# Tokenizer of a vision-tower kernel: the loads of x move from SyncE's queue to ScalarE's, in three pieces instead of two

## The chip, the core and the metric

One core of a Trainium2 chip runs the whole program. The metric is device time in microseconds (us) for one execution. The engines are TensorE (PE, with its weight loads as PEld), VectorE (DVE), ScalarE (ACT), GpSimd (POOL) and SyncE (SP), which here only begins DMAs. Each engine runs its own instruction list; they meet through semaphores, which an instruction raises when it ends and on which another engine waits.

## The reference

64 images of 64 channels and 64x64 pixels become 256 tokens each of 64 features, and these pass two transformer layers. Only the first part, the tokenizer, is touched by the change:

```python
x = features.reshape(b, c, h, s, w, s)                    # s = 4: patches of 4x4 pixels
reduce_feats = x.mean((3, 5)).reshape(b, c, hw).transpose(0, 2, 1)
unf = ...                                                 # the 16 pixels of each patch
q = _ln(reduce_feats, ln_q_w, ln_q_b) @ Wq.T
kv = _ln(unf, ln_kv_w, ln_kv_b) @ Wkv.T
attn = softmax(einsum('bhpd,bhpnd->bhpn', q * scale, k))  # over a patch's 16 pixels, 8 heads
aggre = einsum('bhpn,bhpnd->bhpd', attn, v)
return reduce_feats + aggre @ proj_w.T + proj_b
```

After it come attention, a routed feed-forward layer, a second attention of phase sums, and a feed-forward layer of 16 experts. These phases are the same code in both kernels.

## The kernel before

**Phases.** `program` loads constants and weights, then runs five phases one after another, with a barrier between them: tokenizer, attention, routed_ffn, holographic, experts. Each phase gives every engine its own instruction list.

**The tokenizer's tiling.** Two images make a pair: 2 x 64 channels on 128 partitions, 4096 pixels along the row, 2 MB. There are 32 pairs, and `tok_x` holds four of them (`NX` = 4 slots). A pair is cut into two halves of 2048 columns (1 MB each; `x_in[s][0]` and `x_in[s][1]` are the semaphores of the two halves of slot s) and into eight chunks of 512 columns (`NCH`).

**The steps.** `steps` runs 3 steps ahead of time, 4 written out, a hardware loop over i = 1 to 6 of four steps each, and 4 written out at the end. In step n the engines work on different pairs: the values of pair n, the keys of pair n+2, the statistics and queries of pair a = n+3, and the first sums of pair n+4. Within a step most lists count j = 0 to 7, one per chunk.

- PE, `keys_and_values(n, s, j)`: chunk j's key product for pair n+2 and value product for pair n; the latter raises `vx`. It waits until DVE has read the PSUM banks of chunk j-2 (`kq`, `zmul`). After j = 2 and j = 6 `query_centre` multiplies the pooled sums of pair a (it waits for `pooled` of POOL); after j = 4 `project(n-1)` ends the previous pair; `mean_mm` follows j = 5 and 6, `query_linear` j = 3 and 7.
- DVE, per j: `key` (L681), `value` (L696, raises `zmul`), `reduce` (L690, two chunks behind, it waits for POOL's `zadd`), and the softmax between them.
- POOL, per j: `add_pixels` (L375, raises `zadd`), and the pooling sums between them: `first_rows` (L346) reads `tok_x` itself. The second half of pair a is summed at j = 1 (parts 0 and 1, an `add_pixels` between), the first half of pair a+1 at j = 5 and 6. Both wait for the load of that half.
- ACT, per step: `query_rstd`, `squares` of half 0, `query_square`, the exponential, `query_out`, then `token(n-1)` (L631, it waits for `project`), a table load and `query_rstd` (L613), `rstd_of`, `squares` of half 1, `query_square`, `mean_square`, `base_of`, `query_out` (L625).
- SP, per step: the two loads of pair n+4 into the slot of pair n, and the softmax shares. The shares are written to DRAM (`put_shares`, L299) and read back in eight pieces, each copied over the 8 channels of a head (`spread_shares`, L307, 256 KB each).

The order on SP's queue is that of this list:

```python
if more:
    sp.wait_ge(S["vx"], n * NCH + 4)          # values of chunks 0..3 are done
    load(s, 0, i * NX + (NX + s))             # 1 MB
if there(n + 1):
    put_shares(n + 1, (s + 1) % NX)
    for c in range(NCH - 2):
        spread_shares(n + 1, (s + 1) % NX, c)
if more:
    sp.wait_ge(S["vx"], n * NCH + NCH)        # values of chunks 0..7 are done
    load(s, 1, i * NX + (NX + s))             # 1 MB
if there(n + 1):
    for c in range(NCH - 2, NCH):
        spread_shares(n + 1, (s + 1) % NX, c)
```

Of the kernel before, what the change touches and what calls it, by code (L numbers as in the profile page):

```python
# [25 lines left out]
PIX = IMG * IMG  # L26
P = 128
NP = B // 2
# [168 lines left out]
def tokenizer(nc, ctx, x, K, W, H, psum):  # L197
# [2 lines left out]
    NG = 4  # L200
    HALF = PIX // 2
    HT = TOK // 2

    def sb(name, cols, dt=F32):
        return ctx.enter_context(nc.sbuf_tensor(name, [P, cols], dt))

    def sem(name):
        return ctx.semaphore("tok_" + name)
# [35 lines left out]
    VAR, SCORE, QUERY, MEAN = 4, 5, 6, 7  # L244
    PROJ = MEAN

    x_in = [[sem(f"x_in{s}{h}") for h in "ab"] for s in range(NX)]
    wide_in = [sem(f"wide_in{c}") for c in range(NCH)]
    put = sem("put")
    shared = nc.dram_tensor("tok_shared", (2, P, CH), F32, kind="Internal").ap()  # L250
# [21 lines left out]
    def there(pair):  # L272

        return not isinstance(pair, int) or 0 <= pair < NP
# [12 lines left out]

    @block.sync
    def _(sp):
        def load(s, h, pair):  # L290
            at = s * PIX + h * HALF
            sp.dma_start(xt[:, at:at + HALF], x[pair][:, h * HALF:(h + 1) * HALF]).then_inc(x_in[s][h], 16)

        def put_shares(m, s):

            sp.wait_ge(S["share"], m + 1)
            for c in range(NCH):
                sp.wait_ge(wide_in[c], past(m * 16 - 16))
            sp.dma_start(shared[s % 2], share[:, :]).then_inc(put, 16)  # L299

        def spread_shares(m, s, c):

            row = 32 * (c % NG) + 16 * (c // NG)
            if c == 0:
                sp.wait_ge(put, m * 16 + 16)
            sp.wait_ge(S["zmul"], past(m * NCH - NCH + c + 1))
            sp.dma_start(wide[:, c * CH:(c + 1) * CH],  # L307
                         shared[s % 2, row:row + 16, :].unsqueeze(1).broadcast_to([16, HD, CH])).then_inc(wide_in[c], 16)

        for s in range(NX):  # L310
            for h in range(2):
                load(s, h, s)

        def step(n, i, s):
            more = there(n) and (not isinstance(n, int) or n + NX < NP)
            if more:
                sp.wait_ge(S["vx"], n * NCH + 4)
                load(s, 0, i * NX + (NX + s))
            if there(n + 1):
                put_shares(n + 1, (s + 1) % NX)  # L320
                for c in range(NCH - 2):
                    spread_shares(n + 1, (s + 1) % NX, c)
            if more:
                sp.wait_ge(S["vx"], n * NCH + NCH)
                load(s, 1, i * NX + (NX + s))
            if there(n + 1):
                for c in range(NCH - 2, NCH):
                    spread_shares(n + 1, (s + 1) % NX, c)

        steps(sp, step)  # L330

    @block.gpsimd
    def _(pool):
        G = nc.gpsimd

        def first_rows(a, s, h, loads, part):

            at = s * PIX + h * HALF
            v = xt[:, at:at + HALF].rearrange("p (h i w) -> p h i w", i=STRIDE, w=IMG)
            o = half[:, :].rearrange("p (h i w) -> p h i w", i=2, w=IMG)  # L340
            n = HALF // (STRIDE * IMG) // 2
            if part == 0:
                pool.wait_ge(x_in[s][h], loads)
                pool.wait_ge(S["pooled"], 2 * a + h)
            v, o = v[:, part * n:(part + 1) * n], o[:, part * n:(part + 1) * n]
            G.tensor_tensor(o, v[:, :, 0:2], v[:, :, 2:4], ALU.add).then_inc(S["half"], 1)  # L346

        def second_rows(a, h):

            k = 2 * a + h + 1  # L350
            v = half[:, :].rearrange("p (h i w) -> p h i w", i=2, w=IMG)
            q = quarter[:, :].rearrange("p (h w) -> p h w", w=IMG)
            pool.wait_ge(S["half"], 2 * k)
            G.tensor_tensor(q, v[:, :, 0], v[:, :, 1], ALU.add).then_inc(S["quarter"], 1)  # L354

        def columns(a, s, h):

            k = 2 * a + h + 1
            q = quarter[:, :].rearrange("p (t j) -> p t j", j=4)
            e = eighth[:, :].rearrange("p (t j) -> p t j", j=2)  # L360
            pool.wait_ge(S["quarter"], k)
            G.tensor_tensor(e, q[:, :, 0:2], q[:, :, 2:4], ALU.add).then_inc(S["eighth"], 1)
            at = s * TOK + h * HT
            pool.wait_ge(S["eighth"], k)
            pool.wait_ge(S["base"], past(a - 3))
            pool.wait_ge(S["qc"], past(2 * a - 6))
            G.tensor_tensor(pooled[:, at:at + HT], e[:, :, 0], e[:, :, 1], ALU.add).then_inc(S["pooled"], 1)

        def add_pixels(n, c):

            v = patches(zp[:, (c % 4) * CH:(c % 4 + 1) * CH])
            k = c % 4
            pool.wait_ge(S["zmul"], n * NCH + c + 1)
            pool.wait_ge(S["zred"], past(n * NCH + c - 3))
            G.tensor_tensor(eighths(zh[:, k * (CH // 2):(k + 1) * (CH // 2)]), v[:, :, 0:PX // 2], v[:, :, PX // 2:PX], ALU.add)\  # L375
             .then_inc(S["zadd"], 1)

        def weights_of(m, s):

            pool.wait_ge(S["exp"], m + 1)  # L380
            pool.wait_ge(S["rstd"], m + 1)
            pool.wait_ge(S["share"], m)
            G.tensor_tensor(attn[:, :], score[:, :], rstd[:, (s % 2) * CH:(s % 2 + 1) * CH], ALU.mult).then_inc(S["er"], 1)

        def query_norm(a, h):
            pool.wait_ge(S["qcs"], 2 * a + h + 1)
            pool.wait_ge(S["qr"], 2 * a + h + 1)
            at = h * HT
            G.tensor_tensor(qn[:, at:at + HT], qc[:, at:at + HT], qr[:, at:at + HT], ALU.mult).then_inc(S["qn"], 1)

        def step(n, i, s):
            a, sa = n + AHEAD, (s + AHEAD) % NX
            loads = 16 * (i + (s + AHEAD) // NX + 1)
            for j in range(NCH):
                if j == 0:
                    if there(a):
                        columns(a, sa, 0)
                    if there(n - 1):
                        add_pixels(n - 1, NCH - 1)
                    if there(a - 1):  # L400
                        query_norm(a - 1, 1)
                if j == 1 and there(a):
                    first_rows(a, sa, 1, loads, 0)
                if j > 0 and there(n):
                    add_pixels(n, j - 1)
                if j == 1 and there(a):
                    first_rows(a, sa, 1, loads, 1)
                if j == 2 and there(n + 1):
                    weights_of(n + 1, (s + 1) % NX)
                if j == 3 and there(a):  # L410
                    second_rows(a, 1)
                if j == 4 and there(a):
                    columns(a, sa, 1)
                    query_norm(a, 0)
                if j == 5 and there(a + 1):
                    first_rows(a + 1, s, 0, 16 * (i + 2), 0)
                if j == 6 and there(a + 1):
                    first_rows(a + 1, s, 0, 16 * (i + 2), 1)
                if j == 7 and there(a + 1):
                    second_rows(a + 1, 0)  # L420

        for part in range(2):
            first_rows(0, 0, 0, 16, part)
        second_rows(0, 0)
        steps(pool, step)
        add_pixels(NP - 1, NCH - 1)

    @block.tensor
    def _(pe):
# [9 lines left out]

        def mean_mm(a, s, h, loads):  # L440

            pe.wait_ge(x_in[s][h], loads)
            if h == 0:
                pe.wait_ge(S["mean2"], a)
                if there(a - 4):
# [119 lines left out]
    @block.scalar  # L565
    def _(act):
        A = nc.scalar.activation
        act.wait_ge(S["prep_pe"], 1)
        A(wkc[:, :], ps[:, 0, 0:P], ACT.Copy).then_inc(S["prep_act"], 1)
        A(wvc[:, :], ps[:, 0, P:2 * P], ACT.Copy).then_inc(S["prep_act"], 1)  # L570
# [6 lines left out]

        def squares(a, s, h, loads):

            act.wait_ge(x_in[s][h], loads)  # L580
            act.wait_ge(S["var"], 2 * a + h)
            for c in range(0, 4, 2):
                at = s * PIX + h * HALF + c * CH
                A(sq[:, c * CH:(c + 2) * CH], xt[:, at:at + 2 * CH], ACT.Square).then_inc(S["sq"], 1)  # L584

# [47 lines left out]
        def step(n, i, s):  # L633
            a, sa = n + AHEAD, (s + AHEAD) % NX
            loads = 16 * (i + (s + AHEAD) // NX + 1)
            if there(a - 1):
                query_rstd(a - 1, 1)
            if there(a):
# [7 lines left out]
                token(n - 1, i, s - 1)  # L646
            if there(a):
                query_rstd(a, 0)
            if there(n + 2):
                rstd_of(n + 2, (s + 2) % NX)  # L650
            if there(a):
                squares(a, sa, 1, loads)
                query_square(a, 1)
                mean_square(a)
            if there(n):
                base_of(n, s)
            if there(a):
                query_out(a, sa, 0)

        steps(act, step)  # L660
        token(NP - 1, NP // NX - 1, NX - 1)
# [1456 lines left out]
```

## Time and profile before

| | us |
|---|---|
| three runs: median (lowest to highest) | 2443.34 (2437.45 to 2444.79) |
| the profiled execution | 2444.24 |
| its span, first to last instruction | 2442.5 |
| mean granted TensorE clock over the span | 0.928 of full speed |
| busy over the span: PE, DVE, ACT, POOL | 2041.4, 1699.9, 1389.7, 627.7 |

The profile is of one execution. Busy time is what an engine's own instructions took; register, branch, semaphore and DMA-issuing instructions don't count. An idle time is put down to what ended it. The page's forty slices show DMA traffic and a busy POOL only in the first thirteen slices, about 790 us: that is the tokenizer. After it both are nearly idle.

### The profile page before, as it was taken

How to read it: one execution, taken by the hardware profiler on the slowest of the kernel's cores; microseconds unless marked ns; L12 is line 12 of the kernel's file. 1: busy time of each engine (PE TensorE's matmuls, PEld its weight loads, DVE VectorE, ACT ScalarE, POOL GpSimd, SP SyncE). 2: the span in 40 equal slices, each digit the busy share in tenths (PEclk: the TensorE clock that was granted, in tenths of full speed). 3: DMA queues.
4: the chain of work that ended last, by engine and by line, in shares of the span. 5: the costliest groups of instructions: out<-in, count | busy, mean ns of one | idle time of the engine just before them, and what ended most of it. 6: DMA issues, size and time to landing. Idle time of an engine off the chain costs nothing. (4 is left out here: it accounts for less than half of the span.)

```text
span 2442.5 us, 40382 instructions
## 1 busy us (share of the span) xinstructions
PE 2041.4 (84%) x12862; PEld 979.0 (40%) x12862; DVE 1699.9 (70%) x3753; ACT 1389.7 (57%) x2587; POOL 627.7 (26%) x759
## 2 busy tenths in 40 slices
PE   7887878878787888887777687778779999999997
PEld 2333333333334566555444455555423232323222
DVE  2886767667687565555999656756667777777785
ACT  4554545445453677776777566566535555555553
POOL 6877668677773000000000011001000000000000
PEclk9998999889898899998999889899689999999999
DMA  5767566657664000000000100000000000000000
GB/s 201 207 206 200 172 187 196 181 169 216 178 182 108 1 1 0 0 0 0 1 0 0 26 1 0 0 0 0 0 1 5 7 6 9 4 9 4 9 5 14
DMA packets 72647, 152.97 MB, mean 63 GB/s; under 512 B 25168, under 2 KB 27216, under 8 KB 64080
## 3 DMA queue, kind: packets, MB, share of 16 engines
q1 hardware_dynamic: 72528, 151.30, 21.0%
q8 instruction: 85, 1.39, 0.2%
q14 instruction: 34, 0.28, 0.0%
HBM read 138.69 MB, written 12.58 MB: 62 GB/s over the span
## 5 line engine op out<-in xcount | busy, mean ns | idle before, releaser
L1920 DVE SCALAR_TENSOR_TENSOR mo_hid<-psum,mo_nb,mo_gbs 128x1024 f32<-128x1024 f32 x256 | 328.1, 1282 | 138.2 <-ACT mo_gbs L1789 97.1
L1789 ACT ACTIVATE mo_gbs<-psum 128x1024 f32<-128x1024 f32 x256 | 261.0, 1020 | 226.6 <-PE psum L1692 226.6
L256 PE MATMUL psum<-tok_x,tok_wkc 64*64 64x256 f32 x2048 | 292.0, 405 | 80.9 <-DVE tok_zp L696 64.5
L256 PE MATMUL psum<-tok_x,tok_wvc 64*64 64x256 f32 x2048 | 291.6, 406 | 3.5 <-DVE tok_zp L696 3.3
L1707 PE MATMUL psum<-mo_hid,mo_w2c 128*64 128x512 f32 x1024 | 276.6, 619 | 7.4 <-DVE mo_hid L1920 5.3
L1701 PE MATMUL psum<-mo_hs,mo_stage 64*128 64x512 f32 x1024 | 264.1, 594 | 0.3 <-DVE mo_dsel L1975 0.3
L1441 POOL TENSOR_TENSOR ho_mr<-ho_vps,ho_tab 128x256 f32<-128x256 f32 x32 | 23.2, 726 | 925.2 <-ACT ho_vps L1390 925.1
L681 DVE TENSOR_TENSOR tok_kq<-psum,tok_qs 128x512 f32<-128x512 f32 x256 | 174.6, 682 | 118.9 <-PE psum L256 118.8
L256 PEld LDWEIGHTS psum<-tok_x,tok_wkc 64*64 64x64 f32 x2048 | 134.2, 139 | 306.4 <-issue 267.5
L375 POOL TENSOR_TENSOR tok_zh<-tok_zp 128x256 f32<-128x256 f32 x256 | 189.9, 742 | 31.4 <-DVE tok_zp L696 31.3
L346 POOL TENSOR_TENSOR tok_half<-tok_x 128x512 f32<-128x512 f32 x128 | 163.3, 1278 | 126.3 <-DMA tok_x<-x 126.1
L1847 POOL TENSOR_TENSOR mo_ya<-mo_ya,weights_sb 128x512 f32<-128x512 f32 x16 | 20.5, 1284 | 638.1 <-DVE mo_ya L1935 638.1
L696 DVE TENSOR_TENSOR tok_zp<-psum,tok_wide 128x512 f32<-128x512 f32 x256 | 174.0, 680 | 2.6 <-PE psum L256 2.4
L584 ACT ACTIVATE tok_sq<-tok_x 128x1024 f32<-128x1024 f32 x128 | 127.8, 1045 | 47.7 <-PE psum L256 46.7
L690 DVE TENSOR_REDUCE tok_z<-tok_zh 128x32 f32<-128x256 f32 x256 | 103.2, 403 | 55.0 <-POOL tok_zh L375 55.0
L256 PEld LDWEIGHTS psum<-tok_x,tok_wvc 64*64 64x64 f32 x2048 | 128.7, 139 | 11.8 <-issue 9.6
L1707 PEld LDWEIGHTS psum<-mo_hid,mo_w2c 128*64 128x64 f32 x1024 | 50.7, 135 | 199.7 <-DVE mo_hid L1920 145.5
L1692 PE MATMUL psum<-mo_gts,mo_sel 48*128 48x512 bf16 x512 | 100.3, 388 | 10.3 <-ACT mo_gbs L1789 7.4
L1701 PEld LDWEIGHTS psum<-mo_hs,mo_stage 64*128 64x128 f32 x1024 | 99.9, 193 | 7.2 <-DVE mo_dsel L1975 0.8
L1692 PEld LDWEIGHTS psum<-mo_gts,mo_sel 48*128 48x128 bf16 x512 | 24.7, 93 | 178.0 <-ACT mo_gbs L1789 136.8
L256 PE MATMUL psum<-tok_sq,consts_sb 128*32 128x512 f32 x512 | 78.6, 647 | 16.4 <-issue 16.4
L354 POOL TENSOR_TENSOR tok_quarter<-tok_half 128x512 f32<-128x512 f32 x64 | 91.6, 1431 | 0.5
(299 smaller groups left out, 4265.5 us busy)
## 6 DMA issues: line engine op xcount, KB each, us to landing
tok_x<-x SPq DMA_DIRECT2D x64, 1024.0 KB, 7.6
tok_wide<-tok_shared SPq DMA_DIRECT2D x256, 256.0 KB, 5.2
tok_shared<-tok_share SPq DMA_DIRECT2D x32, 256.0 KB, 2.0
out<-mo_yb SPq DMA_DIRECT2D x64, 64.0 KB, 1.6
weights_sb<-weights_in SPq DMA_DIRECT2D x1, 1789.0 KB, 8.8
consts_sb<-consts SPq DMA_DIRECT2D x1, 1042.0 KB, 4.9
mo_stage<-experts_up SPq DMA_DIRECT2D x2, 512.0 KB, 6.4
mo_wdown<-experts_down SPq DMA_DIRECT2D x1, 512.0 KB, 9.0
```

The source lines that it names most:

```text
L256: return nc.tensor.matmul(out, lhsT, rhs, start=start, stop=stop, **kw)
L346: G.tensor_tensor(o, v[:, :, 0:2], v[:, :, 2:4], ALU.add).then_inc(S["half"], 1)
L375: G.tensor_tensor(eighths(zh[:, k * (CH // 2):(k + 1) * (CH // 2)]), v[:, :, 0:PX // 2], v[:, :, PX // 2:PX], ALU.add)\
L584: A(sq[:, c * CH:(c + 2) * CH], xt[:, at:at + 2 * CH], ACT.Square).then_inc(S["sq"], 1)
L681: V.tensor_tensor(patches(kq[:, c * CH:(c + 1) * CH]), patches(ps[:, KEY[c % 2], :]), over_pixels(qs[:, at:at + CP], CP), ALU.mult).then_i ...
L690: V.tensor_reduce(z[:, at:at + CP], eighths(zh[:, k * (CH // 2):(k + 1) * (CH // 2)]), AX.X, ALU.add).then_inc(S["zred"], 1)
L696: V.tensor_tensor(zp[:, (c % 4) * CH:(c % 4 + 1) * CH], ps[:, VALUE[c % 2], :], wide[:, c * CH:(c + 1) * CH], ALU.mult).then_inc(S["zmul"], 1)
L1692: m = mm(ps[:, GB + img, :], sel[lo:lo + PARTS * NE, P * e:P * e + P], gts[s][lo:lo + PARTS * NE, :], start=True, stop=True)
L1701: m = mm(ps[:, HID + 2 * (e % 2) + img, :], stage[lo:lo + 64, FF * e:FF * e + FF], hs[s][lo:lo + 64, :], start=True, stop=True)
L1707: m = mm(ps[64 * img:64 * img + 64, Y, :], w2c[:, C * e:C * e + C], hid[e % 2][:, UT * img:UT * img + UT], start=False, stop=(e == NE - 1))
L1789: A(images(gbs[e % 2]), ps[:, GB:GB + 2, :], ACT.Copy).then_inc(S["gbs"], 1)
L1920: V.scalar_tensor_tensor(images(hid[e % 2]), ps[:, at:at + 2, :], nb1[:, e:e + 1], images(gbs[e % 2]), ALU.max, ALU.mult)\
```

## The change

The loads of x are issued by ACT instead of SP. Each pair is loaded in three pieces: the first half (chunks 0 to 3, 1 MB), the third quarter (chunks 4 and 5, 512 KB) and the last quarter (chunks 6 and 7, 512 KB), each with a semaphore of its own. In ACT's step the first is issued behind `query_rstd(a, 0)`, the second behind `squares` of half 1, with a wait for the values of chunks 0 to 5, and the third at the end of the step behind `query_out(a, 0)`. SP keeps the shares alone. POOL's two parts of the second half wait for a quarter each; PE and ACT wait for both quarters where they waited for the half.

```diff
+    PARTS_OF_X = ((0, HALF), (HALF, HALF + HALF // 2), (HALF + HALF // 2, PIX))
...
-    x_in = [[sem(f"x_in{s}{h}") for h in "ab"] for s in range(NX)]
+    x_in = [[sem(f"x_in{s}{h}") for h in "abc"] for s in range(NX)]
...
     @block.sync
-        for s in range(NX):
-            for h in range(2):
-                load(s, h, s)
-
         def step(n, i, s):
-            more = there(n) and (not isinstance(n, int) or n + NX < NP)
-            if more:
-                sp.wait_ge(S["vx"], n * NCH + 4)
-                load(s, 0, i * NX + (NX + s))
             if there(n + 1):
                 put_shares(n + 1, (s + 1) % NX)
-                for c in range(NCH - 2):
-                    spread_shares(n + 1, (s + 1) % NX, c)
-            if more:
-                sp.wait_ge(S["vx"], n * NCH + NCH)
-                load(s, 1, i * NX + (NX + s))
-            if there(n + 1):
-                for c in range(NCH - 2, NCH):
+                for c in range(NCH):
                     spread_shares(n + 1, (s + 1) % NX, c)
...
     # first_rows, POOL
+            if h == 1:
+                pool.wait_ge(x_in[s][1 + part], loads)
+            elif part == 0:
+                pool.wait_ge(x_in[s][0], loads)
             if part == 0:
-                pool.wait_ge(x_in[s][h], loads)
...
     # mean_mm, PE, and the same in squares, ACT
-            pe.wait_ge(x_in[s][h], loads)
+            for p in ((0,), (1, 2))[h]:
+                pe.wait_ge(x_in[s][p], loads)
...
     @block.scalar
+        def load(s, p, pair):
+            lo, hi = PARTS_OF_X[p]
+            act.dma_start(xt[:, s * PIX + lo:s * PIX + hi], x[pair][:, lo:hi]).then_inc(x_in[s][p], 16)
+
+        for s in range(NX):
+            for p in range(3):
+                load(s, p, s)
...
     # step, ACT
                 query_rstd(a, 0)
+            if more:
+                act.wait_ge(S["vx"], n * NCH + 4)
+                load(s, 0, then)
             if there(n + 2):
                 rstd_of(n + 2, (s + 2) % NX)
             if there(a):
                 squares(a, sa, 1, loads)
+            if more:
+                act.wait_ge(S["vx"], n * NCH + 6)
+                load(s, 1, then)
+            if there(a):
                 query_square(a, 1)
                 mean_square(a)
             if there(n):
                 base_of(n, s)
             if there(a):
                 query_out(a, sa, 0)
+            if more:
+                act.wait_ge(S["vx"], n * NCH + NCH)
+                load(s, 2, then)
```

## Rows read from the trace of the kernel before

**Rows 1.** The 32 token copies of ACT: line L631, and the 29th copy in the timeline.
```profile
L631 ACT ACTIVATE tokens<-psum x32: 383/383/384, 88.8 to 776.6; 128x256 f32 x24, 128x256 f32<-128x256 f32 x8
...
745.31 0.38 ACT L631 ACTIVATE tokens<-psum 128x256 f32<-128x256 f32 x1 [2.70 <-PE psum L256]
```

**Rows 2.** Four steps of one loop pass: length, busy PE, PEld, DVE, ACT, POOL; clock, DMA.
```profile
352.20:370.40 18.20, 17.55 (x192) 7.41 (x184) 14.00 (x27) 11.62 (x20) 12.81 (x17) 1.00 0.79 236
370.40:394.70 24.30, 19.42 (x192) 8.03 (x192) 18.12 (x35) 11.96 (x20) 19.00 (x24) 0.93 0.67 196
394.70:415.80 21.10, 17.82 (x192) 7.70 (x192) 16.44 (x32) 11.97 (x21) 16.88 (x22) 1.00 0.70 211
415.80:447.80 32.00, 23.44 (x196) 9.32 (x200) 19.03 (x37) 11.95 (x20) 20.90 (x26) 0.79 0.48 141
```

**Rows 3.** Waits from 90 to 777 us: who waited for whom, total, times, longest.
```profile
POOL tok_half L346 <- DMA tok_x<-x: 106.0, 26, 5.9
...
PE psum L256 <- DVE tok_zp L696: 66.8, 68, 3.1
...
PE psum L256 <- issue: 32.5, 10, 6.1
...
PE psum L256 <- POOL tok_pooled L367: 22.2, 22, 1.1
```

**Rows 4.** Timeline of POOL: start, us, instruction, idle time before it.
```profile
391.56 1.27 POOL L346 TENSOR_TENSOR tok_half<-tok_x 128x512 f32<-128x512 f32 x1 [4.99 <-DMA tok_x<-x]
...
393.47 1.27 POOL L346 TENSOR_TENSOR tok_half<-tok_x 128x512 f32<-128x512 f32 x1
...
401.80 1.27 POOL L346 TENSOR_TENSOR tok_half<-tok_x 128x512 f32<-128x512 f32 x1
403.03 0.72 POOL L375 TENSOR_TENSOR tok_zh<-tok_zp 128x256 f32<-128x256 f32 x1
...
413.18 1.27 POOL L346 TENSOR_TENSOR tok_half<-tok_x 128x512 f32<-128x512 f32 x1 [3.91 <-DMA tok_x<-x]
```

**Rows 5.** Timeline of SP's queue over the same stretch.
```profile
400.36 3.73 SPq L307 DMA_DIRECT2D tok_wide<-tok_shared  x6
404.33 0.39 SPq L292 DMA_DIRECT2D tok_x<-x  x1
...
411.88 0.34 SPq L292 DMA_DIRECT2D tok_x<-x  x1
```

**Rows 6.** The share reads, line L307 (256 KB each): time to landing.
```profile
DMA to landing us min/median/max: 3.0/5.2/11.3
```

**Rows 7.** SP's loads of x, line L292: issue ns min/median/max, then time to landing.
```profile
L292 SPq DMA_DIRECT2D tok_x<-x x64: 327/339/1581, 10.4 to 713.5; - x64
...
DMA to landing us min/median/max: 5.0/7.6/18.7
```

**Rows 8.** Timeline of ACT over the same stretch.
```profile
394.72 0.38 ACT L631 ACTIVATE tokens<-psum 128x256 f32 x1 [2.34 <-PE psum L256]
...
396.42 0.37 ACT L613 ACTIVATE tok_qr<-psum,consts_sb 128x128 f32<-128x128 f32 x1
...
403.85 0.37 ACT L625 ACTIVATE tok_qs<-psum,tok_small 128x128 f32<-128x128 f32 x1 [0.50 <-PE psum L256]
```

**Rows 9.** Line L612 from 394 to 397 us: ACT's sequencer; duration, first and last start.
```profile
L612 ACTq EVENT_SEMAPHORE  x1: 17/17/17, 394.7 to 394.7; - x1
```

**Rows 10.** Timeline of DVE after POOL's sum at 403.03.
```profile
404.55 0.41 DVE L690 TENSOR_REDUCE tok_z<-tok_zh 128x32 f32<-128x256 f32 x1
405.78 0.69 DVE L681 TENSOR_TENSOR tok_kq<-psum,tok_qs 128x512 f32<-128x512 f32 x1 [0.82 <-PE psum L256]
```

**Rows 11.** The start of the tokenizer: SP's first loads, ACT's first copy, PE's first wait.
```profile
10.42 4.30 SPq L292 DMA_DIRECT2D tok_x<-x  x8
...
13.17 0.28 ACT L569 ACTIVATE tok_wkc<-psum 128x128 f32<-128x128 f32 x1 [1.47 <-PE psum L256]
...
20.66 0.77 PE L256 MATMUL psum<-tok_pooled,consts_sb 128*128 128x128 f32 x2 [6.28 <-issue]
```

More of the change, by code:

```diff
@@ L289, in _ @@
     def _(sp):
-        def load(s, h, pair):
-            at = s * PIX + h * HALF
-            sp.dma_start(xt[:, at:at + HALF], x[pair][:, h * HALF:(h + 1) * HALF]).then_inc(x_in[s][h], 16)
         def put_shares(m, s):
@@ L578, in squares @@
         def squares(a, s, h, loads):
-            act.wait_ge(x_in[s][h], loads)
+            for p in ((0,), (1, 2))[h]:
+                act.wait_ge(x_in[s][p], loads)
             act.wait_ge(S["var"], 2 * a + h)
@@ L635, in step @@
             loads = 16 * (i + (s + AHEAD) // NX + 1)
+            more = there(n) and (not isinstance(n, int) or n + NX < NP)
+            then = i * NX + (NX + s)
             if there(a - 1):
```

## The prediction

> **What bounds the kernel now.** I read the page's forty slices first: x is moved only in the tokenizer, so only this stage can change. Its clock is the token copy of ACT, which starts when `project` has ended a pair. The copies run from 88.8 to 776.6 us [rows 1]: 31 steps in 687.8 us. One loop pass, cut at its token copies, has steps of 18.2, 24.3, 21.1 and 32.0 us [rows 2]. Three kinds have to be kept apart. The last three steps (745.3 to 776.6, together 31.3 us) [rows 1] have no loads left. The 32.0 step crosses the loop's back edge: PE waits there for "issue", ten times in the stage, 32.5 us together, twice at each of five crossings [rows 3], and the granted clock averages 0.79 [rows 2]. I take 32.0 for each of the five. The other 23 steps then average (687.8 - 31.3 - 160.0) / 23 = 21.6 us.
>
> The 18.2 step is the floor: PE is busy 17.55 of it at a granted clock of 1.00 [rows 2], the upper of the two levels, 2.4 GHz. The 21.1 step has the same clock, so its 2.9 us more are waiting. The view of waits says on whom: POOL waits for x 26 times, 106.0 us together, 4.1 us each; PE waits 66.8 us for DVE's product and 22.2 us for POOL's pooled sums [rows 3]. POOL's order ties these together: at j = 1 it stands before `first_rows` of half 1 (4.99 and 3.91 us of idleness, 21.6 us apart) [rows 4], and behind that stand the `add_pixels` that DVE's `reduce` needs and the pooled sums that PE needs.
>
> Why does half 1 come late? SP issues it at 404.33, right behind six share reads that began at 400.36 [rows 5]; POOL gets it at 413.18 [rows 4], so it took about 8.8 us. It is a closed ring: values of chunk 7 on PE, load, `first_rows`, pooled sums, PE again. From the sum at 391.56 to the issue at 404.33 are 12.8 us, and 12.8 + 8.8 = 21.6, the average found above. POOL's waits for x are thus on the path, although POOL's own work is only 17.4 us a step (mean of the four steps) [rows 2]. Half 0 is no part of it: it is issued at 411.88 [rows 5], 3.9 us ahead of the token at 415.8 [rows 2], and the sum at 401.80 that uses such a load shows no wait [rows 4].
>
> **The change part by part.** *The third quarter* leaves after chunk 5's values and behind `squares`, in the step before POOL wants it, as 512 KB. Its landing isn't in the trace: at least the 3.0 of a 256 KB read alone [rows 6], at most the 8.8 of the contended 1 MB. I take 5.0, what a whole 1 MB takes alone, since share reads run beside half of that [rows 7]. It leaves before `query_out` at 403.85 [rows 8] and so lands before about 409, where POOL now begins to wait (413.18 - 3.91 = 409.27) [rows 4]. At 8.8 the wait of part 0 would be up to 3.4 us, but then from an issue at `query_out`'s time, the latest possible. I take nothing.
>
> *The last quarter* leaves behind `query_out`, at 404.2 (403.85 + 0.37) plus an issue of 0.5, where SP issued at 404.33: no later by more than 0.4. POOL needs it 1.9 us later than now (393.47 against 391.56) [rows 4], behind part 0 and one `add_pixels`. At 5 us it lands at 409.7, and POOL would ask for it at 411.2: no wait. At 8.8 it waits 2.3.
>
> *The first half* is the part that gets worse. SP issued it 3.9 us ahead of the token; on ACT it stands behind the token copy, the table load ahead of `query_rstd`, and that itself. How long behind is not shown, since no DMA is issued by ACT before. Upper bound: the end of `query_rstd`, 396.42 + 0.37 - 394.72 = 2.1 us after the token [rows 8], plus 0.5 for registers and issue. Lower bound: ACT's sequencer executed the wait of L612 at 394.7 [rows 9], while the token copy (394.72, 0.38 us) was still running [rows 8], so it doesn't stay with the engine; nothing later holds it, and the load leaves 0.5 after the token. I take the lower bound as the likelier, because the row shows the sequencer ahead. The Trainium skill (Perfetto Trace Analysis, section Sequencer Loop) has the sequencer push an engine's instruction into a queue and read on; by it every step would have the early issue, and the sum would go by the floor of 18.2 (2360) instead of by the middle that I take below; the row shows it at one place only.
>
> With a landing of 5.0 (alone) to 7.6 (median) [rows 7], POOL gets half 0 between 5.5 and 10.2 us after the token. Today it starts that sum 7.1 after it (401.80 - 394.72) [rows 4, 8], of which some 4 us come from the earlier wait for half 1. So half 0 closes a new ring: sum, `add_pixels`, DVE's reduce, keys and values, PE to j = 4, `project`, token, load. From the sum at 401.80 to the token at 415.8 are 14.0 us [rows 4, 2]; in it DVE came to the reduce 0.80 after the `add_pixels` was done (404.55 - 403.75) [rows 10, 4] and waited 0.82 for PE [rows 10]. Without these it is 12.4. The new ring lasts 12.4 + 5.5 = 17.9 at best, 12.4 + 2.6 + 5.0 = 20.0 with the late issue. PE's floor of 18.2 is above the first. Three engines would be near full (PE 17.55, POOL 17.4, DVE 16.9 as means or in the floor step) [rows 2], so I don't expect the floor itself but the middle of 18.2 and 20.0: 19.1 us.
>
> *ACT's issues.* Three a step at 0.5 us are 1.5 us of its sequencer. ACT is busy 12.0 of 21.1 us [rows 2]; the first hides behind the 1.3 us between token copy and `query_rstd` [rows 8], the second behind `squares`, the third in the idle time until PE's next step. Each wait before them (`vx`) is met by then, as what stands ahead of it waited for a later PE result; only the second could wait, and behind it stand `query_square`, `mean_square` and `query_out`, which PE and DVE need a step later. I take nothing; without cover it would be 1.5 x 28 = 42 us.
>
> *SP's queue.* The last two share reads no longer stand behind 1 MB and its wait. They are needed at chunks 6 and 7 of the next step, nearly a step later: nothing. *Start:* ACT begins 12 loads where SP needed 4.30 us for eight [rows 11], 6.5 us by that rate, so its first copy comes at 16.9 instead of 13.17. PE does no step work before 20.66 [rows 11], where it needs POOL's sums, not ACT: nothing, else 3.7 us once.
>
> *Sum.* 23 x (21.6 - 19.1) = 57.5. At the five crossings a part of the wait is hidden by PE's own stall; between nothing and 2.5 each I take half, 6. So 63.5 off 2444.2 (1.7 above its span): 2381. The profiled execution is 0.9 above the median of the runs, so against the median 2380.
>
> **The rivals.** *A, the last quarter lands no sooner.* Pieces on two queues share one transfer path, so the quarter takes the 8.8 of today. POOL then gains only what it can do ahead, 1.9 us a step [rows 4]: 23 x 1.9 = 44, time 2400. For it speaks that the six share reads are in flight at the same moment [rows 5]; against it that the bytes are halved. The Trainium skill (DMA: Bandwidth & Descriptors, section Issuing engines are not separate DMA queues) states that DMAs of all issuing engines run on the same 16 DMA engines and that a second queue saves only issue time.
>
> *B, the wait moves.* Half 0 takes the place of half 1: late issue (2.6) and a contended landing of 6.6 give 9.2 after the token, and 12.4 + 9.2 = 21.6 is today's step: 2444. For it: the wait is only shifted from j = 1 to j = 5; against: half 0 now lands in 5.0 when nothing else moves, and the share reads start after it.
>
> *C, slower.* The same place, past that point: half 0 issued behind `query_rstd` and landing in the median 7.6 gives 12.4 + 10.2 = 22.6, 1.0 more in 23 steps: 2467. It decides from 9.2 us between token and landing on; each us past it costs 23. With the untouched 14.0 it would be 2504.
>
> **How the numbers follow.** Forecast 0.62, A 0.13, B 0.10, C 0.15. The forecast's own range goes from the floor in every step and 2.5 at the crossings (23 x 3.4 + 12 = 90: 2354) to late issue (23 x 1.6 = 37: 2407). Two in ten may be left out: C, and a little at the bottom, so 2356 to 2446. Faster 0.75 (forecast and A), same 0.10 (B), slower 0.15 (C). Within 0.3% is 7 us, about what the three runs differ by.
>
> **What would show it.** POOL's wait for x at j = 1 gone, and one of 1 to 2 us at j = 5; token copies 19 us apart outside the crossings; PE's waits for DVE's product and POOL's sums halved; ACT's first issue within 0.5 us of the token copy and before `query_rstd`. Wrong if that issue comes after `query_rstd`, if half 0 takes over 7 us, or if POOL still waits 4 us anywhere in a step.

## The result and the profile after

| | before | after |
|---|---|---|
| median of 22 runs each (lowest to highest), us | 2444.24 (2434.88 to 2457.89) | 2432.16 (2425.45 to 2441.78) |
| ratio after/before, 95% interval | | 0.9951 [0.9937, 0.9964] |
| span of the profiled execution, us | 2442.5 | 2436.6 |

The change makes the kernel faster by 12 us (0.5%) where 64 were forecast. I read the token copies first. The copies of the kernel after, line and timeline as in [rows 1], then four steps of a loop pass, as in [rows 2]:

```profile
L627 ACT ACTIVATE tokens<-psum x32: 384/384/385, 94.6 to 767.0; 128x256 f32 x24, 128x256 f32<-128x256 f32 x8
```

```profile
352.20:373.20 21.00, 17.86 (x196) 7.81 (x192) 16.87 (x33) 11.65 (x21) 17.73 (x22) 1.00 0.74 214
373.20:394.80 21.60, 17.81 (x196) 7.78 (x194) 17.15 (x33) 11.74 (x20) 17.41 (x22) 1.00 0.68 208
394.80:415.70 20.90, 17.85 (x196) 7.82 (x196) 17.25 (x33) 11.74 (x21) 17.45 (x22) 1.00 0.67 214
415.70:442.20 26.50, 19.89 (x196) 8.50 (x192) 17.22 (x33) 11.73 (x20) 17.24 (x22) 0.87 0.57 171
```

Before, an ordinary step of the shown pass took between 18.2 and 24.3 us [rows 2]; after, the three shown are nearly alike, 20.9 to 21.6, while PE is busy for 17.8 of each at the upper clock level. Something waits some 3 us in every step, as before, but regularly. The prediction's own division (last three steps, five crossings, 23 others) gives 21.6 us an ordinary step before and 21.7 after; a crossing 32.0 and 28.0. The tokenizer's last token copy comes 9.6 us sooner: 20.2 from the crossings, less 5.8 by which the first copy is late (94.6 against 88.8), 3.2 in the ordinary steps and 1.6 in the last three.

Who waits now, by the view of waits from 90 to 777 us of the kernel after, against [rows 3]:

```profile
PE psum L257 <- DVE tok_zp L704: 79.6, 82, 2.7
...
DVE tok_zp L704 <- DMA tok_wide<-tok_shared: 68.6, 23, 4.4
...
POOL tok_half L332 <- DMA tok_x<-x: 53.2, 27, 3.0
...
PE psum L257 <- issue: 33.9, 10, 4.8
```

POOL's wait for x is halved, from 106.0 us, as was intended, and all 27 waits that are left end with the landing of half 0. But DVE now waits 68.6 us for the spread shares, 23 times, 3.0 us each; this row did not exist before. So PE's wait for DVE's product grew from 66.8 to 79.6. The next two views say why. The queue of SP and the timeline of ACT in the kernel after, over one step (start, us, instruction, idle time before it):

```profile
375.47 0.33 SPq L296 DMA_DIRECT2D tok_shared<-tok_share  x1
380.63 5.02 SPq L304 DMA_DIRECT2D tok_wide<-tok_shared  x8
397.08 0.33 SPq L296 DMA_DIRECT2D tok_shared<-tok_share  x1
402.21 5.67 SPq L304 DMA_DIRECT2D tok_wide<-tok_shared  x8
```

```profile
394.82 0.38 ACT L627 ACTIVATE tokens<-psum 128x256 f32 x1 [2.33 <-PE psum L257]
395.16 0.34 ACTq L558 DMA_DIRECT2D tok_x<-x  x1
395.22 1.28 ACT L609 ACT_TABLE_LOAD   x1
396.52 0.37 ACT L609 ACTIVATE tok_qr<-psum,consts_sb 128x128 f32<-128x128 f32 x1
...
397.78 0.34 ACTq L558 DMA_DIRECT2D tok_x<-x  x1
...
401.76 0.34 ACTq L558 DMA_DIRECT2D tok_x<-x  x1
```

ACT issues half 0's megabyte at 395.16 and SP the share put at 397.08, 1.9 us later. The reads behind it, which wait for its landing, begin only at 402.21: 5.1 us, for 256 KB. How long each transfer took in the kernel after (KB, then the median us from issue to landing), from 90 to 777 us:

```profile
tok_wide<-tok_shared SPq DMA_DIRECT2D x240, 256.0 KB, 6.5
tok_x<-x ACTq DMA_DIRECT2D x27, 1024.0 KB, 5.3
tok_x<-x ACTq DMA_DIRECT2D x54, 512.0 KB, 4.7
tok_shared<-tok_share SPq DMA_DIRECT2D x30, 256.0 KB, 4.9
```

The loads of x land fast: 5.3 and 4.7 us, where [rows 7] had a median of 7.6. The share put takes 4.9 us; before, the same view gave 2.0. Now DVE and POOL of the kernel after:

```profile
385.85 0.69 DVE L704 TENSOR_TENSOR tok_zp<-psum,tok_wide 128x512 f32<-128x512 f32 x1 [3.31 <-DMA tok_wide<-tok_shared]
...
395.45 1.27 DVE L731 TENSOR_TENSOR tok_share<-tok_attn,tok_rden 128x512 f32<-128x512 f32 x1
...
406.66 0.69 DVE L704 TENSOR_TENSOR tok_zp<-psum,tok_wide 128x512 f32<-128x512 f32 x1 [2.50 <-DMA tok_wide<-tok_shared]
```

```profile
386.37 1.28 POOL L332 TENSOR_TENSOR tok_half<-tok_x 128x512 f32<-128x512 f32 x1
...
388.28 1.27 POOL L332 TENSOR_TENSOR tok_half<-tok_x 128x512 f32<-128x512 f32 x1
...
400.55 1.27 POOL L332 TENSOR_TENSOR tok_half<-tok_x 128x512 f32<-128x512 f32 x1 [1.78 <-DMA tok_x<-x]
```

POOL's sums over the second half (386.37, 388.28) no longer wait at all; that over half 0 waits 1.78. DVE shows a closed ring: the first product of a step (chunk 0) waits for piece 0 of the shares; 11.2 us after it (385.85 to 397.08) this step's shares are put; the put takes 5.1, and the read of piece 0 releases the next first product 4.5 after it was issued. 11.2 + 5.1 + 4.5 = 20.8, and the next first product is at 406.66, 20.8 later. The 11.2 us hold no wait: in the window from the product to the put, with the columns of [rows 2], DVE is busy for 11.16 of 11.23.

```profile
385.85:397.08 11.23, 8.42 (x90) 4.13 (x90) 11.16 (x21) 4.84 (x9) 9.16 (x11) 1.00 0.55 144
```

And in 23 of the 26 steps between 110 and 700 us DVE's first product starts 0.1 to 0.2 us after the read of piece 0 has landed. So no wait for POOL or PE lies in this ring; it is DVE's work, the put and the read.

### The profile page after: what moved, and what is told of

The parts are those of the page before. It is cut to its first block and busy times, and to the rows that moved or that the text cites. A ratio compares the mean times of both kernels' runs of the same rounds, so it can differ in the third digit from the quotient of the medians.

```text
span 2436.6 us, 40530 instructions
## 1 busy us (share of the span) xinstructions
PE 2036.5 (84%) x12862; PEld 980.9 (40%) x12862; DVE 1704.8 (70%) x3753; ACT 1385.6 (57%) x2587; POOL 628.3 (26%) x759
## 5 line engine op out<-in xcount | busy, mean ns | idle before, releaser
L698 DVE TENSOR_REDUCE tok_z<-tok_zh 128x32 f32<-128x256 f32 x256 | 102.9, 402 | 18.1 <-POOL tok_zh L361 17.8
L609 ACT ACTIVATE tok_qr<-psum,consts_sb 128x128 f32<-128x128 f32 x64 | 23.5, 368 | 104.2 <-PE psum L257 103.8
L340 POOL TENSOR_TENSOR tok_quarter<-tok_half 128x512 f32<-128x512 f32 x64 | 81.5, 1274 | 0.5
```

What stands on the lines that cost most here:

```text
L698: V.tensor_reduce(z[:, at:at + CP], eighths(zh[:, k * (CH // 2):(k + 1) * (CH // 2)]), AX.X, ALU.add).then_inc(S["zred"], 1)
```

## The experiments

Theory T: half 0's new place, just ahead of the share put, delays the put and the first read, and the ring through the shares sets the step. Rivals: POOL's remaining wait for x sets it; or ScalarE's issues themselves cost. In the table, "step" is the mean of the 23 ordinary steps, worked out as above from each run's token copies; "crossing" that of the five steps over the back edge; "put" is the median landing over the whole profile; "first read" the median landing of the first of the eight reads of a step, taken over the steps between 110 and 700 us. Each kernel below "after" was timed 5 to 12 times, and its ratio is to runs of the kernel before that were timed with it (medians 2441.7 to 2442.3).

| kernel | median us | ratio to before, 95% | step | crossing | put | first read |
|---|---|---|---|---|---|---|
| before | 2444.2 | | 21.6 | 32.0 | 2.0 | 3.3 |
| after | 2432.2 | 0.9951 [0.9937, 0.9964] | 21.7 | 28.0 | 4.9 | 5.2 |
| h0_sp_early | 2379.6 | 0.9737 [0.9720, 0.9755] | 19.2 | 30.2 | 2.1 | 4.3 |
| h0_act_early | 2375.2 | 0.9729 [0.9715, 0.9743] | 19.1 | 28.8 | 2.2 | 4.4 |
| h0_sp_late | 2431.1 | 0.9954 [0.9935, 0.9973] | 21.7 | 26.7 | 5.5 | 4.9 |
| h0_tiny | 2379.1 | 0.9747 [0.9732, 0.9761] | 19.1 | 30.1 | 2.1 | 4.2 |
| halves_act | 2443.7 | 1.0011 [0.9995, 1.0027] | 21.4 | 32.9 | 2.0 | 3.2 |
| quarters_late | 2426.9 | 0.9941 [0.9917, 0.9964] | 20.9 | 31.7 | 2.0 | 3.3 |
| split_sp | 2394.2 | 0.9804 [0.9786, 0.9823] | 20.0 | 30.4 | 2.1 | 4.3 |
| start_sp | 2427.1 | 0.9942 [0.9924, 0.9960] | 21.7 | 27.3 | 5.0 | 5.4 |
| act_early_start | 2378.5 | 0.9745 [0.9729, 0.9761] | 19.2 | 30.0 | 2.1 | 4.4 |
| h0_after_put | 2580.2 | 1.0563 [1.0537, 1.0589] | 27.0 | 32.3 | 2.0 | 6.0 |

**Place against issuing engine: half 0 early or late, from SP or from ACT.** The kernel after is "late, from ACT". Three edits of it fill the square.

Early, from SP:

```diff
 act:   if there(a):
            query_rstd(a, 0)
-       if more:
-           act.wait_ge(S["vx"], n * NCH + 4)
-           load(s, 0, then)
 sp:    def step(n, i, s):
+           if more:
+               sp.wait_ge(S["vx"], n * NCH + 4)
+               load(s, 0, i * NX + (NX + s))
            if there(n + 1):
                put_shares(n + 1, (s + 1) % NX)
```

> Half 0 is taken from ScalarE and issued by SyncE again, after chunk 3's values and ahead of the share put, as in the kernel before; the quarters stay on ScalarE as in the changed kernel. Theory (position): half 0's 1 MB, issued 1.6 to 1.9 us ahead of the share put in the changed kernel, is what makes the put land in 5 us instead of 2 and the first share read in over 5 instead of 3.2, so DVE waits 68.6 us for the wide shares. Here the put lands in 2 to 3 us, DVE's wait for the shares falls below 20 us, ordinary steps fall from 21.8 to 19 to 20 us, and the time is 2370 to 2395. Rival (POOL): the 53 us that POOL still waits for x set the step; then the put gets faster, the step stays at 21 to 22, and the time is 2425 to 2435. Rival (issues on ScalarE): two of three issues remain there, so at most a third of the loss comes back: 2415 to 2430.

Early, from ACT: the same three lines are moved to stand ahead of the token copy.

```diff
+           if more:
+               act.wait_ge(S["vx"], n * NCH + 4)
+               load(s, 0, then)
            if there(n - 1):
                token(n - 1, i, s - 1)
            if there(a):
                query_rstd(a, 0)
-           if more:
-               act.wait_ge(S["vx"], n * NCH + 4)
-               load(s, 0, then)
```

> Half 0 stays on ScalarE's queue but is issued ahead of the token copy (its wait for chunk 3's values stands there too), some 3 us earlier than in the changed kernel; nothing else differs. Theory (position): as with SyncE issuing it early, put at 2 to 3.5 us, ordinary steps 19 to 20, time 2370 to 2400. Rival (the issuing engine): ScalarE's sequencer, or its queue, is what costs, so the early issue helps nothing or holds the token copy back: 2430 to 2445. Rival (POOL): step unchanged, 2425 to 2435.

Late, from SP: as the first edit, with one more wait.

```diff
            if more:
                sp.wait_ge(S["vx"], n * NCH + 4)
+               if there(n - 1):
+                   sp.wait_ge(S["tok"], n)
                load(s, 0, i * NX + (NX + s))
```

> Half 0 is issued by SyncE, but only after the token copy is done, right ahead of the share put: the place in time that it has in the changed kernel, on SyncE's queue. Theory (position): the put still lands in 5 us or more, ordinary steps stay at 21.5 to 23, time 2425 to 2460. Rival (the issuing engine): with ScalarE relieved of it the time falls below 2410.

Measured: early 2379.6 (SP) and 2375.2 (ACT); late 2431.1 (SP) and 2432.2 (ACT, the kernel after). The place is worth 52 to 57 us, the engine that issues nothing that these runs can tell. ScalarE's issues fall as a rival, since ScalarE may issue all three pieces. POOL's wait for x is not told apart by this square, as an early half 0 takes it away too: in the kernel after all of it ends with half 0's landing, in h0_act_early all 21 waits (23.5 us) end with the last quarter's. What speaks against it is the timeline above: the ring through the shares holds no wait for POOL, and it lasts as long as the step. The early issue from ACT, its queue and then SP's, in the kernel h0_act_early:

```profile
375.51 0.34 ACTq L558 DMA_DIRECT2D tok_x<-x  x1
378.43 0.38 ACT L627 ACTIVATE tokens<-psum 128x256 f32 x1 [2.34 <-PE psum L257]
...
381.39 0.34 ACTq L558 DMA_DIRECT2D tok_x<-x  x1
```

```profile
381.06 0.33 SPq L296 DMA_DIRECT2D tok_shared<-tok_share  x1
383.40 6.83 SPq L304 DMA_DIRECT2D tok_wide<-tok_shared  x8
```

and its waits from 90 to 777 us:

```profile
PE psum L257 <- DVE tok_zp L704: 45.2, 56, 1.7
...
POOL tok_half L332 <- DMA tok_x<-x: 23.5, 21, 2.1
...
DVE tok_zp L704 <- DMA tok_wide<-tok_shared: 2.7, 3, 1.4
```

Half 0 leaves 2.9 us ahead of the token copy (375.51, 378.43) and 5.5 ahead of the put, which it no longer delays (381.06 to 383.40). The third quarter is issued 0.3 us behind the put here (381.39), so it is not what delays the put either. The first read is another matter: it takes 4.2 to 4.4 us in the early kernels whose third quarter leaves in the step's middle, and 3.2 to 3.3 in halves_act, quarters_late and the kernel before, so of its 5.2 in the kernel after only some 0.8 goes with the late half 0. DVE's wait for the shares falls from 68.6 to 2.7. With the ring's 11.2 us the three kinds of kernel come out: late 11.2 + 4.9 + 5.2 = 21.3 and 11.2 + 5.5 + 4.9 = 21.6 (measured 21.7 both); early 11.2 + 2.2 + 4.4 = 17.8, below PE's floor of 18.2 [rows 2], so that the ring no longer sets the step (measured 19.1; what sets it there no run took apart). In h0_sp_late, whose two transfers share SP's queue, the rows are

```profile
DVE tok_zp L711 <- DMA tok_wide<-tok_shared: 72.4, 26, 4.5
```

```profile
tok_shared<-tok_share SPq DMA_DIRECT2D x30, 256.0 KB, 5.5
```

The Trainium skill (DMA: Bandwidth & Descriptors, section Issuing engines are not separate DMA queues) states that DMAs of all issuing engines run on the same 16 DMA engines and interleave. The trace agrees: a load from ACT's queue delays SP's put from 2.0 to 4.9 us, nearly as one from SP's own does (5.5).

**The bytes of half 0.** Only the load in the loop changes:

```diff
                act.wait_ge(S["vx"], n * NCH + 4)
-               load(s, 0, then)
+               act.dma_start(xt[:, s * PIX:s * PIX + 64], x[then][:, 0:64]).then_inc(x_in[s][0], 16)
```

> As the changed kernel, but the load of half 0 in the loop moves 64 of its 2048 columns, so most of the first half of x stays that of an earlier pair (left out: most of half 0's bytes). Every issue, wait and queue is as in the changed kernel. Theory (position): without the megabyte the put lands in about 2 us again, DVE's wait for the shares all but goes, ordinary steps are 18.5 to 19.5, time 2350 to 2385. Rivals (POOL, or ScalarE's issues): POOL's wait at half 0 goes as well, so this run alone does not separate POOL's wait from DVE's; under the rival of ScalarE's issues the time stays at 2425 to 2435.

2379.1 us, put 2.1, step 19.1: with the issue and its wait in place and the bytes gone, the loss is gone. Moving the bytes 3 us forward gains as much as removing them.

**What freed POOL: the queue, the split, or the third quarter's earlier leaving.** All three keep half 0 early. halves_act issues it on ACT and leaves the second half whole (the waits of POOL, PE and ACT go by halves again, as before the change):

```diff
-    PARTS_OF_X = ((0, HALF), (HALF, HALF + HALF // 2), (HALF + HALF // 2, PIX))
+    PARTS_OF_X = ((0, HALF), (HALF, PIX))
...
-       if more:
-           act.wait_ge(S["vx"], n * NCH + 6)
-           load(s, 1, then)
...
            act.wait_ge(S["vx"], n * NCH + NCH)
-           load(s, 2, then)
+           load(s, 1, then)
```

> The first half is issued early on ScalarE (ahead of the token copy), and the second half is not split: its 1 MB leaves ScalarE where the last quarter left, after chunk 7's values; the start has eight halves. Theory (the split frees GpSimd): the second half lands about 8 us after its issue, GpSimd waits for it about 4 us a step as in the kernel before, and the ring of 12.8 + 8 to 8.8 us closes again: ordinary steps 20.8 to 21.6, time 2415 to 2440. Rival (the queue frees it): because the issue no longer stands behind six share reads on SyncE, the half lands in 5 to 6 us and the time is 2375 to 2395.

quarters_late has two pieces, both issued at the end:

```diff
-       if more:
-           act.wait_ge(S["vx"], n * NCH + 6)
-           load(s, 1, then)
...
            act.wait_ge(S["vx"], n * NCH + NCH)
+           load(s, 1, then)
            load(s, 2, then)
```

> First half early on ScalarE; the third and the last quarter both leave ScalarE one right behind the other after chunk 7's values, where the last quarter leaves in the changed kernel. Theory (what frees GpSimd is that the third quarter leaves in the step's middle, not that there are two pieces): the first of the two lands no sooner than some 6 to 8 us after the issue, GpSimd still waits 2.5 to 4 us a step for it, ordinary steps 20.3 to 21.5, time 2410 to 2440. Rival (the smaller piece is enough): it lands in 4 to 5 us and the time is 2375 to 2395.

split_sp has the third quarter in the step's middle, but everything on SP:

```diff
 sp:    def step(n, i, s):
+           if more:
+               sp.wait_ge(S["vx"], n * NCH + 4)
+               load(s, 0, then)
            if there(n + 1):
                put_shares(n + 1, (s + 1) % NX)
-               for c in range(NCH):
+           if more:
+               sp.wait_ge(S["vx"], n * NCH + 6)
+               load(s, 1, then)
+           if there(n + 1):
+               for c in range(NCH - 2):
                    spread_shares(n + 1, (s + 1) % NX, c)
+           if more:
+               sp.wait_ge(S["vx"], n * NCH + NCH)
+               load(s, 2, then)
+           if there(n + 1):
+               for c in range(NCH - 2, NCH):
+                   spread_shares(n + 1, (s + 1) % NX, c)
```

> All three pieces are issued by SyncE: the first half early (after chunk 3's values, ahead of the share put), the third quarter right behind the put once chunk 5's values are there, the last quarter after chunk 7's behind six share reads; the start's twelve pieces too. ScalarE issues nothing. Theory (place and split decide, not the issuing engine): ordinary steps 19 to 20 and a time of 2370 to 2395. Rival (the second queue is needed): the last quarter waits in SyncE's ring behind the share reads and GpSimd waits over 3 us for it, time 2410 to 2435.

POOL's waits for x from 90 to 777 us, in halves_act, quarters_late and split_sp:

```profile
POOL tok_half L329 <- DMA tok_x<-x: 109.8, 27, 5.8
```

```profile
POOL tok_half L332 <- DMA tok_x<-x: 75.7, 37, 4.8
```

```profile
POOL tok_half L354 <- DMA tok_x<-x: 45.3, 20, 4.1
```

The queue alone gives nothing: with the half whole, ACT's queue leaves POOL's wait (109.8 against 106.0) and the time (2443.7) where they were; the time is 4 us above what I expected at most. Two pieces without the earlier place give 17 us of halves_act's time. The earlier place gives most: split_sp, with all of it on SP, is at 2394.2. The second queue is worth the last 15 to 19 us (h0_sp_early's 2379.6 and h0_act_early's 2375.2 against 2394.2): on SP the last quarter is issued behind six reads, at 378.05 in one step, where the token copy was at 369.6. Over 26 steps it leaves a median of 8.9 us after the token copy there and 7.1 from ACT in h0_act_early, and POOL's wait is 23.5 instead of 45.3. The Trainium skill (DMA: Bandwidth & Descriptors, section Issuing engines are not separate DMA queues) says that issuing from several engines saves only the time of the issue. The later issue on SP agrees with that as the reason for the 15 to 19 us; that it is the whole of it is likely, not shown.

**The start.** start_sp and act_early_start let SyncE begin the twelve first loads, the one with half 0 late, the other early:

```diff
 sp:
+       for s in range(NX):
+           for p in range(3):
+               load(s, p, s)
        steps(sp, step)
 act:
-       for s in range(NX):
-           for p in range(3):
-               load(s, p, s)
        act.wait_ge(S["prep_pe"], 1)
```

> As the changed kernel, but the twelve loads ahead of the loop are begun by SyncE, so ScalarE has no issues ahead of its first copies. Theory (they cost only their own small delay once): the first token copy comes 0.5 to 1 us earlier and the time is 2429 to 2432. Rival (they cause the whole 5.8 us by which the first token copy is late): 2425 to 2428.

> Half 0 on ScalarE ahead of the token copy, and the twelve loads ahead of the loop by SyncE: both repairs together. If they add up it is 0.5 to 1 us below the run with the early half 0 alone, 2373 to 2376; if the start costs the whole 5.8 us, 2369 to 2371.

start_sp's 2427.1 us lies where the rival put it, but its interval overlaps that of the kernel after, and on top of the early half 0 the same edit gives 2378.5 against 2375.2: no gain, and outside both ranges. The first token copy says more. With the twelve issues on ACT it comes at 88.7 us in quarters_late and at 94.6 in the kernel after, so by themselves they do not make it late. In the kernel after DVE's product at 84.25 already waits 3.71 us for the shares: the ring is at work from its first turn. But in start_sp the copy comes at 91.7, 2.9 us sooner than in the kernel after where 0.5 to 1 was expected, and beside the early half 0 the same edit moves it from 91.0 to 90.7 only. So beside the late half 0 a part of the lateness may come from the issues; how the two add up no run shows. The start of ACT in the kernel after, to set beside [rows 11]:

```profile
10.38 6.39 ACTq L558 DMA_DIRECT2D tok_x<-x  x12
16.80 1.28 ACT L564 ACT_TABLE_LOAD   x1 [16.80 <-issue]
18.09 0.28 ACT L564 ACTIVATE tok_wkc<-psum 128x128 f32<-128x128 f32 x1
```

**The ring through half 0, measured by itself.** The prediction held that half 0, if late enough, closes a ring of 12.4 us plus its own delay. Here it is later still:

```diff
+           if more:
+               act.wait_ge(S["vx"], n * NCH + 4)
+               act.wait_ge(put, n * 16 + 32)
+               load(s, 0, then)
            if there(a):
                query_square(a, 1)
```

(and the three lines after `query_rstd` are gone).

> Half 0 leaves ScalarE still later than in the changed kernel: only when the share put has landed, about 4 us after the token copy, beside the eight share reads. Theory: the put lands in 2 us again, but half 0 takes 7 to 9 us beside the reads and lands 11 to 13 us after the token copy; with the predicted ring of 12.4 us from GpSimd's sum at half 0 to the next token copy an ordinary step is 23.4 to 25.4, GpSimd waits for x 3 to 5 us a step, and the time is 2465 to 2515. Rival (the ring through half 0 has more slack than 12.4 us says): below 2440.

2580.2 us: slower even than expected, and in this kernel the put takes 2.0 and DVE has no wait for the shares in the view. The ring exists, and its numbers stand in the timelines of ACT and POOL and in the windows of one step (length, busy PE, PEld, DVE, ACT, POOL; clock, DMA) of this kernel:

```profile
346.09 0.38 ACT L627 ACTIVATE tokens<-psum 128x256 f32 x1 [3.96 <-PE psum L257]
...
349.72 0.34 ACTq L558 DMA_DIRECT2D tok_x<-x  x1
...
373.29 0.38 ACT L627 ACTIVATE tokens<-psum 128x256 f32 x1 [4.06 <-PE psum L257]
```

```profile
359.03 1.27 POOL L332 TENSOR_TENSOR tok_half<-tok_x 128x512 f32<-128x512 f32 x1 [8.97 <-DMA tok_x<-x]
```

```profile
346.10:359.00 12.90, 11.31 (x126) 4.04 (x118) 5.42 (x10) 7.00 (x14) 3.88 (x6) 1.00 0.76 241
359.00:366.00 7.00, 2.58 (x18) 1.38 (x18) 4.96 (x10) 1.99 (x2) 6.73 (x9) 0.62 0.76 196
366.00:373.30 7.30, 7.30 (x53) 3.20 (x56) 7.04 (x14) 2.72 (x6) 7.30 (x9) 0.66 0.00 0
```

Half 0 reaches POOL 12.9 us after the token copy (359.03 - 346.09), within what I expected (11 to 13), and POOL waits 8.97, not 3 to 5. From that sum to the next token copy are 14.3 us, not 12.4: PE, idle for most of 359 to 366, is busy throughout the next 7.3 us at a granted clock of 0.66, where the three shown ordinary steps of the kernel after had 1.00; that this makes up the 1.9 us is likely, not shown. 12.9 + 14.3 = 27.2, the step.

## Why the prediction was wrong

The direction was right, the size a fifth, and the direction owes much to luck: in the ordinary steps, where 57.5 of the 63.5 us were to come from, nothing was gained, and the gain came at the crossings, where 6 were forecast. **The step that failed is "SP's queue"**, which priced only the last two share reads, needed "nearly a step later", and put the term at "nothing". That is true of these two. The put and the read of piece 0 were never costed: piece 0 is needed by chunk 0 of the very next step, and half 0 had just been placed ahead of the put, by 1.3 to 1.9 us in most steps. The prediction saw that half 0 comes later and asked only who waits for half 0; who waits behind it was not asked. Before, half 0 left 3.9 us ahead of the token copy and had landed when the shares were put. The put went from 2.0 to 4.9 us, the ring through it took the step from about 19.1 back to 21.7, and the cost is the 52 to 57 us between late and early half 0.

Point by point:

- **Half 1 frees POOL: right.** Its wait at j = 1 is gone. (In h0_act_early, with shorter steps, 23.5 us of it are back, all for the last quarter, so this hung on the long step.) The third quarter lands in a median of 4.7 us together with the last (5.0 was taken for each). halves_act and quarters_late show that the split with the third quarter's earlier place does it, and split_sp that the queue adds 15 to 19 us.
- **ACT's sequencer runs ahead: right.** The issue comes 0.34 us after the token copy begins and ahead of `query_rstd` in the shown step, and 0.1 to 0.4 us after it in all 27 loads of half 0 that follow a token copy. By the Trainium skill (Perfetto Trace Analysis, section Sequencer Loop) this should hold in every step; the trace agrees (395.16, while the token copy of 394.82 still ran), but the floor of 18.2 that the prediction tied to it did not follow.
- **Half 0 for POOL: right.** It lands in 5.3, POOL's sum starts 5.7 us after the token copy (400.55 - 394.82) and waits 1.78 (1 to 2 were forecast). This wait did not set the step.
- **The ordinary step of 19.1: wrong as the result of this change**, 21.7 instead. Both early kernels have it (19.1 and 19.2), but with half 0 leaving 3 us sooner than the prediction had it, so the match does not show the ring that the number was taken from. 57.5 us of the sum became a loss of 3.
- **The crossings: 20 instead of 6.** A crossing takes 28.0 instead of 32.0. But before, it was followed by a step of 18.2 that caught up, and now by one of 21.0, so a whole pass of four steps is only 2.7 us shorter (from the end of the first crossing to the end of the fifth, 383.5 us before and 372.9 after, over four passes). PE's wait for "issue" hardly changed (32.5 and 33.9). In the table the three kernels with half 0 late as in the change (after, h0_sp_late, start_sp) have the shortest crossings, 26.7 to 28.0, and those with it early 28.8 to 32.9, so the shorter crossing goes with the late half 0 rather than with POOL's freed wait; why, no run took apart.
- **The start: nothing, not refuted.** The times with and without the twelve issues overlap, although ACT's first copy comes later than estimated (18.09 against 16.9) and start_sp's first token copy came 2.9 us sooner.
- **Rivals.** A (the last quarter lands no sooner) and C did not come. B, no gain because the wait moves, came close in time and was right that a wait takes the place of the old one; but it moved to DVE and the shares, not to POOL and half 0.
- **ACT's issues: nothing, right**: h0_act_early has all of them.
- **What would show it.** The sign at ACT's issue came, and PE's wait for POOL's sums, 22.2 us before, is in no row after. But PE's wait for DVE's product rose from 66.8 to 79.6 where it was to be halved, and the copies are not 19 us apart. None of the three signs of being wrong came: all of them looked at the loads of x, and the loss sat in the transfer behind one.

Of the 9.6 us that the tokenizer gains in the two profiled executions, 5.9 are left in their spans; the medians differ by 12.1. Which part of this is scatter of single executions I can't say; the runs of one kernel spread over 16 us (after) and 23 us (before).

The best kernel of the study is h0_act_early, 2375.2 us, 2.7% below the kernel before. It differs from the change by three lines moved.

## What to carry to other kernels

When a transfer is moved, price it for what lands behind it as well as for who waits for it: list every DMA that leaves within its landing time on any queue, and follow each to its consumer and round to its own next issue. Such a ring (here 11.2 us of work, the put, the first read) says from two landings whether it passes the floor. A large load that is needed late belongs in a gap ahead of the small transfer that is needed soon, and a large load whose consumer is next is better cut so that its first piece can leave earlier; which engine issues it comes after that.

## What the runs showed of the hardware

- A 256 KB put on SP's queue, issued 1.9 us after a 1 MB load on ACT's queue, landed after it (402.1 against 400.4 us), though it takes 2.0 where no load of x is in flight, as in the kernel before. The Trainium skill (DMA: Bandwidth & Descriptors, section Queues, rings and completion order) has each DMA engine take turns between the queues, a whole packet at a time. A put that is held up by the load agrees with that; that the turns are the reason, and how large they are, no run here shows.
- Issuing one 1 MB load of each step some 3 us earlier, out of the way of a 256 KB put, was worth 52 to 57 us of 2432, at the same bytes.
- In h0_after_put, PE was busy for 2.6 of the 7.0 us after its wait at a granted clock of 0.62, and for all of the next 7.3 at 0.66, between the two levels (1.2 and 2.4 GHz). The ring, expected at 12.4 us beside the transfer, took 14.3 there.
